# Constant products ahead of the natural scores in a cross-attention layer

### Which function is being tuned?

```python
def _L1_xattn_ref(x, z, Wq, Wkv, Wo):
    Q = (x @ Wq.T).reshape(B, xN, NUM_HEADS, HEAD_DIM)
    KV = (z @ Wkv.T).reshape(B, zN, 2, NUM_HEADS, HEAD_DIM)
    K, V = KV[:, :, 0], KV[:, :, 1]
    attn = jnp.einsum('bqhd,bkhd->bhqk', Q, K) * SCALE
    attn = jax.nn.softmax(attn, axis=-1)
    O = jnp.einsum('bhqk,bkhd->bqhd', attn, V).reshape(B, xN, DIM)
    return O @ Wo.T
...
x = x + _L1_xattn_ref(_layernorm(x), ctx_512, L1_xattn_Wq, L1_xattn_Wkv, L1_xattn_Wo)
x = x + _L1_ffn_ref(_layernorm(x), L1_ffn_gate_w, L1_ffn_gate_up_proj, L1_ffn_down_proj)
```

### Which lines change?

In each slot with natural scores, three products of a constant mask with the identity are written to the bank that the scores then overwrite; the wait for that bank stands ahead of them, and ahead of the wait for the stacked queries. In the twelve slots of steps -2 to 0, six such products are issued without natural scores. Nothing reads what they write.

```diff
 CTX_UNITS = NJ // 2
+BUSY = 3
 CTX_FIRST, CTX_LAST = -2, B + 4
...
             def ctx_scores(b, u):
 
+                at_least(pe, A.nat_free[u % 2], 2 * b + u // 2)
+                for _ in range(BUSY):
+                    pe.matmul(nat_ps[u % 2][:, 0:T], identb[:, :], mask_nat[:, :, :], start=True, stop=True)
                 if u == 0:
                     if b == 0:
                         pe.wait_ge(kc_in, 32)
                     pe.wait_ge(A.stack_in, 96 * (b + 1))
-                at_least(pe, A.nat_free[u % 2], 2 * b + u // 2)
                 for i in range(2):
...
                 if alive(s - 1):
                     ctx_scores(s - 1, k)
+                elif s < 1:
+                    for _ in range(2 * BUSY):
+                        pe.matmul(nat_ps[k % 2][:, 0:T], identb[:, :], mask_nat[:, :, :], start=True, stop=True)
                 e, b = ctx_shared(s, k, "b")
```

### What did one profiled run look like?

One profiled execution on the slowest core, in us unless ns is written; L12 is line 12 of the kernel. 1 busy time (PEld: TensorE's weight loads), 2 busy tenths in 40 slices (PEclk: granted clock), 3 DMA queues, 4 the chain that ended last, 5 costly groups with the idle time before them and its releaser, 6 DMA issues. The chain is left out here.

```text
span 1401.2 us, 22564 instructions
## 1 busy us (share of the span) xinstructions
PE 1175.8 (84%) x6971; PEld 677.3 (48%) x6991; DVE 843.4 (60%) x2567; ACT 502.6 (36%) x1000; POOL 346.7 (25%) x540
## 2 busy tenths in 40 slices
PE   5269999999998599999999999477767459999993
PEld 4146666666664244444444444234434226666662
DVE  2266767676762577667667664467766635555554
ACT  2115555555555123323323322143333123333331
POOL 2323232423310000000000000334665633232321
PEclk9989999999999699999999999699888579999997
DMA  7976545444430998000000000011111111111115
GB/s 184 216 212 177 125 93 116 99 110 102 108 72 2 268 286 271 1 1 0 0 1 0 0 0 1 24 48 37 55 55 50 36 42 42 42 42 42 42 42 189
DMA packets 118160, 113.29 MB, mean 81 GB/s; under 512 B 14960, under 2 KB 109936, under 8 KB 115552
## 3 DMA queue, kind: packets, MB, share of 16 engines
q1 hardware_dynamic: 113728, 102.80, 29.2%
q0 software_dynamic: 4320, 9.12, 1.9%
HBM read 49.72 MB, written 54.69 MB: 75 GB/s over the span
## 5 line engine op out<-in xcount | busy, mean ns | idle before, releaser
L880 ACT ACTIVATE region<-bank 128x512 f32<-128x512 f32 x136 | 81.2, 597 | 237.6 <-PE bank L1648 237.5
L1224 DVE TENSOR_TENSOR region<-region,bank 128x512 f32<-128x512 f32 x136 | 93.5, 687 | 112.3 <-PE bank L1651 99.7
L846 ACT ACTIVATE region<-bank 128x512 f32<-128x512 f32 x256 | 139.1, 596 | 61.2 <-PE bank L1515 60.8
L1660 PE MATMUL bank<-region 128*128 128x512 f32 x272 | 140.6, 598 | 6.6 <-DVE region L1232 3.5
L1648 PE MATMUL bank<-region 128*128 128x512 f32 x272 | 140.9, 600 | 1.0 <-ACT region L871 0.8
L1651 PE MATMUL bank<-region 128*128 128x512 f32 x272 | 139.5, 594 | 0.0
L686 POOL TENSOR_SCALAR var_e<-mv 128x2 f32<-128x2 f32 (+1 forms) x40 | 8.9, 223 | 513.2 <-DVE mv L1009 513.2
L1054 DVE TENSOR_REDUCE nmax<-bank 128x2 f32<-128x512 f32 x128 | 88.1, 688 | 54.6 <-PE bank L1488 54.1
L776 POOL DMA_INDIRECT y_dram<-region,meta_i x71 | 68.0, 958 | 179.5 <-ACT region L967 176.1
L1417 DVE COPY region<-bank 128x512 f32<-128x512 f32 x71 | 49.1, 692 | 80.9 <-PE bank L1820 80.9
L1229 DVE TENSOR_TENSOR region<-region,bank 128x512 f32<-128x512 f32 x128 | 88.0, 688 | 13.0
(11 more groups left out here) (263 smaller groups left out, 2366.5 us busy)
## 6 DMA issues: line engine op xcount, KB each, us to landing
xs_dram<-yu SPq DMA_DIRECT2D x1, 17884.0 KB, 71.0
region<-own_q_scr SPq DMA_DIRECT2D x16, 768.0 KB, 5.9
region<-kc_scr SPq DMA_DIRECT2D x2, 3072.0 KB, 50.9
own_q_scr<-q_parts SPq DMA_DIRECT2D x32, 192.0 KB, 2.8
region<-own_k_scr SPq DMA_DIRECT2D x32, 192.0 KB, 5.6
region<-q_parts SPq DMA_DIRECT2D x96, 64.0 KB, 2.5
region<-xs_dram SPq DMA_DIRECT2D x71, 68.0 KB, 1.8
own_q_scr<-q_parts SPq DMA_DIRECT2D x32, 128.0 KB, 2.8
```

Of the source, the lines that this page charges most:

```text
L846: act.activation(PR_OWN[u % 4][:, i, :], tr_ps[i][:, :], ACT.Exp, scale=SCALE).then_inc(O.probs[i], 1)
L880: act.activation(hid_s[:, slot, :], gate_ps[slot][:, :], ACT.Silu).then_inc(f.s_ready, 1)
L1224: dve.tensor_tensor(hid_t[:, slot, :], hid_s[:, slot, :], up_ps[slot][:, :], ALU.mult)\
L1660: pe.matmul(y_ps[:, :], w_down, hid_h[:, 1 - slot, :], start=(u == 1), stop=(u == units))\
```

### What were the times without the change?

| what | before |
|---|---|
| time, median of 3 runs | 1403.94 us (1401.32 to 1404.21) |
| profiled execution, its own time | 1403.03 us |
| its span | 1401.2 us |
| TensorE busy (matmul) | 1175.8 us, 84% |
| VectorE busy | 843.4 us, 60% |
| ScalarE busy | 502.6 us, 36% |
| GpSimd busy | 346.7 us, 25% |
| mean granted clock of TensorE | 0.938 of full speed |

### Faster or slower?

Change in run time: +0.32%.

The change made the kernel slower: 1408.66 us (median of 5, 1406.23 to 1412.45) against 1403.94 us, a ratio of 1.0032 with a 95% interval from 1.0019 to 1.0046. (All ratios here are those on record with their intervals; they are not quotients of the two medians, which would be 1.0034 here.) The prediction said 1401 us, faster.

The account below looks back on a forecast made before the run. No engine was taken as full; the second attention layer's blocks run on a ring of waits between engines. From 1403.9 us, +8 us for added products and -11 us from the clock gave about 1401 us, range 1389 to 1413.

Parts of the forecast that it names:

- the price: Second attention layer's 16 blocks: added products free in slot 0, delaying scores 0.32 us in three other slots; half counted, +8 us.
- the other half: Half of the 15 us of score delays in 16 blocks, left uncounted because VectorE and the queries are late.
- the gain: Half-clock work in the disturbed blocks and first slots returns to higher clock; about two thirds counted, -11 us.
- the eight disturbed blocks: Attention blocks with half-clock spells, judged from 980 to 1015 us: 3.8 us back per 2.7 blocks, 11 us over eight.
- up to 5 us in the first slots: First slots of the attention layer, at clock 0.65: hold up to 5 us more to win.
- The stated strongest way to the other side: Query wait too long for three products, clock still falls, products paid fully, partly at double price: 1414 us; slower 0.36.
- the stated range: Whole kernel's forecast time: 1389 to 1413 us around an expected 1401 us.

### Why was the prediction wrong?

**The main cause.** The kernel became 0.32% slower (1.0019 to 1.0046) because in blocks 3 to 7 of the attention layer the added products stand on the path in all four slots, while TensorE's clock was already at 0.97 there and did not rise. Each three products delay the scores behind them by 0.33 us, and a block went from 10.50 to 11.72 us; the five blocks took 60.1 us in place of 54.9. Over the traces of all variants these blocks took 54.8 to 58.0 us without products (five traces, clock 1.00 to 0.88) and 60.1 to 62.6 with three (four traces, 0.97 to 0.89). With products in these five blocks alone the kernel was slower by 0.49% (0.33 to 0.64), part of it by a lower clock behind them; with the whole change but without them it was within the noise of before (1.0005, 0.9989 to 1.0020). Six products in place of three made such a block 12.98 us, at full clock and with the same work on the other engines, so hardly anything in it hides a product.

**The step that failed first: the price.** The prediction took the products of a block's slot 0 as free, since they would fall into the wait for the stacked queries, and counted half of the rest: 8 us, or 0.5 us a block. The 18.1 us of that wait were a total over the layer: about 9.1 us ahead of block 3, 0.4 us in blocks 3 to 7, 6.9 us in blocks 8 to 14. So in blocks 3 to 7 slot 0 was paid like the others, and half was too little: 1.22 us of the 1.3 us of products reached the block's period. The lateness of VectorE and of the queries, which was to absorb the other half, did not absorb it. As the timeline of a block reads, TensorE's waits there are part of a ring: TensorE ends a product, VectorE and GpSimd work on it, TensorE goes on. TensorE's idle times at these handovers were 1.08 and 1.02 us and became 0.85 and 1.26 us; their sum stayed at 2.1 us, and so it did with six products (0.52 and 1.55 us).

**The step that failed second: the gain.** Up to 11 us in the eight disturbed blocks and up to 5 us in the first slots were to come back from the clock, and two thirds of that, 11 us, were counted. In blocks 8 to 14 the clock did rise, from 0.87 to 0.92, but 90.1 us became 90.0. As an estimate from this one pair of traces the sum closes: 7 blocks with 12 products of 0.11 us are 9.2 us; 6.1 us of it went into the wait for the queries (6.9 us before, 0.8 after); half-clock time fell by about 2 x 0.05 x 90 = 9 us, of which TensorE was busy 76%, and half of that work time, 3.4 us, came back. 9.2 - 6.1 - 3.4 is -0.3 us. Single traces vary here, but the ten traces taken together agree: the five with products in blocks 8 to 14 have a mean clock of 0.88 and 92.5 us there, the five without have 0.81 and 92.1 us. So the mechanism, a higher clock in these blocks, was right, and about what was won was paid. Products in blocks 8 to 15 alone gave no gain (1.0014, 1.0000 to 1.0027).

**The first slots.** Up to 5 us were held to lie in a higher clock at the start, from a window of 35 us with 14.82 us of work. Of that work only 4.0 us lie in the first slots' stretch, from 881 to 898.2 us; at its clock of 0.63 some 1.5 us could come back, as an estimate. With the products in the first slots alone the clock up to the first scores was 0.95 in place of 0.63, and these scores came at 898.0 us in place of 898.2; the time did not move (1.0006, 0.9988 to 1.0024). TensorE was busy 4.0 of those 17.2 us before, so this stretch is not paced by its products; what paces it no run here shows.

**What was right.** A constant product of 256 columns costs 0.11 us at full clock, as worked out from the transposed scores: three moved the scores by 0.33 us, and by 0.64 us in a spell at half clock (in the trace with products in blocks 3 to 7 alone, from 948.86 to 949.50 us). The stated strongest way to the other side, products paid while the clock returns too little, is near to what happened, at 1408.7 us and not 1414. But its place was another: most was lost in blocks where the clock stayed near full, not where it still fell. The measured time lies inside the stated range, which reaches to both sides of the time before; the direction was wrong.

**What stays open.** The parts do not add up: products in blocks 0 to 7 alone cost 0.77% (0.55 to 0.99), more than the whole change. Between their two traces the difference is 7.2 us: 2.4 us in blocks 0 to 2 (clock 0.64 against 0.72 with the whole change), 2.5 us in blocks 3 to 7 (0.89 against 0.97) and 2.2 us in the last block with the run-out (0.68 against 0.83). In the trace with products in blocks 3 to 7 alone the clock behind them was 0.74 where it was 0.87 before, and over twelve executions the mean clock of the whole kernel was 0.927 (median) against 0.932. Products elsewhere give part of that back (without the first slots' products the change cost 0.50%, 0.31 to 0.69), but the intervals overlap, and why added work lowers the clock of later blocks was not settled. The last block with the run-out was 2.6 us faster at a clock of 0.83 against 0.67. Of the five traces with products in blocks 8 to 15, four show a higher clock there (0.78 to 0.83, 36.2 to 37.8 us); the one of the whole change without blocks 3 to 7 does not (0.67, 40.8 us), so no product is shown to bring it.

### What carries over to other kernels?

Before filling TensorE with unused products to hold its clock, read the granted clock by stage: where it is already full, such added products can only cost. Here they cost nearly in full, in a stage whose idle times of TensorE are handovers to other engines. Locate a wait in time before counting on it: a total over a layer said 18.1 us, and the blocks that paid had 0.4 us of it. Judge such a change by the time of stretches cut at the same work, not by the clock.

### What did the runs show of the hardware?

The granted clock and the time came apart. Over the executions of each kernel the median of the mean clock was 0.932 before, 0.947 with the change and 0.945 with the change without blocks 3 to 7, and the times were 0.32% longer and unchanged (1.0005).

The Trainium skill, page "TensorE: Matmul & The Clock Gate", section "Terms", puts the penalty of throttling at the throttled time times one minus the granted share of pulses. By that rule the rise from 0.932 to 0.945 over 1405 us, some 37 us less at half clock, would be worth about 18 us as an estimate. The measured times show no such gain (1.0005, 0.9989 to 1.0020). They do not test the rule by itself, for the products that won the clock cost time too (9.2 us in blocks 8 to 14, before what falls into waits), and TensorE was idle in part of the half-clock time (busy 61.3 of 90.1 us in those blocks before).

One fall of the clock came without a pause longer than 2.1 us. Before the change the 6 us from 986 to 992 us held 1.86 us of matmul work in several pieces, with idle times of 1.58, 1.09 and 2.09 us between them (the last one reaches to 992.62), and the next 6 us ran at 0.50.
